# Graph attention layer: probabilities transposed by 32x32 blocks on VectorE and placed by DMA through DRAM

## The diff under test

The probabilities are no longer transposed on TensorE. VectorE transposes each 32x32 block of a graph's probabilities in one instruction (prob_squares), four DMAs a graph write the blocks to DRAM, and one DMA reads them back in the order that pT needs (turn_probs). pT now holds all four graphs, and the MLP's h_f32 lies in the memory of prob, so gelu waits for the block transposes and maxima waits for h_lo. The softmax of all four graphs is done a cycle ahead, attention of the four graphs stands between the up chunks, the down products alternate between banks 6 and 7, and GpSimd takes all of hidden_lo. The last cycle no longer works in halves. The diff, cut to its core:

```diff
-DOWN_BANKS = (6, 6, 7, 6)
-QK_BANKS = (6, 7, 0, 1)
-V_BANKS = (0, 1, 0, 1)
+DOWN_BANKS = (6, 7, 6, 7)
+QK_BANKS = (6, 2, 3, 0)
+V_BANKS = (1, 0, 1, 0)
-UP_BANKS = (2, 3, 4, 5, 2, 3, 6, 6)
+UP_BANKS = (2, 3, 4, 5, 2, 3, 4, 5)
-        h_f32 = sb("h_f32", [P, FC, TOK])
+        pT = sb("pT", [P, G, R, HEADS, S // R])
+        h_f32 = prob[:, :, :, :].rearrange("p g h s -> p (g h s)").rearrange("p (f t) -> p f t", f=FC)
+        prob_blocks = sb("prob_blocks", [P, 2, R, HEADS, S // R])
+        blocks_dram = nc.dram_tensor("blocks_dram", (G, R, S // R, R, HEADS * S // R), F32, kind="Internal").ap()
 # SyncE
+            def turn_probs(i, j, blocks, attended):
+                hold_for(sp, blocks_ok, blocks, sp_passed)
+                wait(sp, pe_pv, attended)
+                for a in range(R):
+                    sp.dma_start(blocks_dram[j, :, :, a, :].rearrange("b k f -> k b f"),
+                                 prob_blocks[a * D:(a + 1) * D, j % 2, :, :, :].rearrange("k b h q -> k b (h q)")
+                                 ).then_inc(blocks_out[j], 16)
+                wait(sp, blocks_out[j], i * 64 + 64)
...
+                sp.dma_start(pT[:, j, :, :, :].rearrange("p a h q -> p (a h q)"),
+                             blocks_dram[j].rearrange("b k a f -> (b k) (a f)")).then_inc(pT_in[j], 16)
 # TensorE
             def values(i, graphs):
                 for j in graphs:
-                    if j < 2:
-                        wait(pe, qk_ok, i * 4 + KC + j + 1)
-                    else:
+                    if j == 1:
+                        wait(pe, qk_ok, i * 4 + 4)
+                    if j >= 2:
                         wait(pe, v_ok, i * 3 + j - 1)
             def attend(i, j):
-                if j == 1 or j == 3:
-                    wait(pe, x2_ok, i * G + j)
-                wait(pe, pT_a_ok, i * G + (j + 1))
-                wait(pe, pT_b_ok, i * G + (j + 1))
+                if j > 0:
+                    wait(pe, x2_ok, i * G + j)
...
+                wait(pe, pT_in[j], i * 16 + 16)
...
-                                         pT[:, h, :], start=True, stop=True)
+                                         pT[:, j, :, h, :], start=True, stop=True)
+            def up_and_attend(i, m, with_next):
+                mlp_up(m, 0)
+                mlp_up(m, 1)
+                wait(pe, y_ok, Y_START + m * G)
+                attend(i, 0)
+                mlp_up(m, 2)
+                project(i, 0)
+                mlp_up(m, 3)
+                attend(i, 1)
+                mlp_up(m, 4)
+                project(i, 1)
+                mlp_up(m, 5)
+                attend(i, 2)
+                mlp_up(m, 6)
+                project(i, 2)
+                if with_next:
+                    transpose_x(i + 1)
+                mlp_up(m, 7)
+                attend(i, 3)
             def cycle(i):
...
+                wait(pe, max_ok, i * G * KC + G * KC)
+                up_and_attend(i, m, True)
+                q_k(i + 1, m, (0,))
+                project(i, 3)
+                q_k(i + 1, m, (1, 2, 3))
+                values(i + 1, (0,))
+                wait(pe, h_ok, m * FC + FC)
                 scores(i + 1, 0)
...
+                values(i + 1, (1, 2, 3))
+                mlp_down(m, 0)
+                scores(i + 1, 1)
                 wait(pe, x2_ok, i * G + G)
+                mlp_down(m, 1)
+                mlp_down(m, 2)
+                wait(pe, v_ok, i * 3 + 6)
+                wait(pe, v3_ok, i + 2)
                 mlp_transpose(i)
+                mlp_down(m, 3)
             def first_cycle():
...
+                q_k(1, None, (0, 1, 2, 3))
+                for j in range(G):
+                    attend(0, j)
+                    project(0, j)
+                values(1, (0,))
                 scores(1, 0)
 # ScalarE
+            def gelu(m, f, blocks=True):
+                wait(act, pe_w1, m * FC + (f + 1))
+                if f % 2 == 0 and blocks:
+                    wait(act, blocks_ok, m * G + G + (f // 2 + 1))
...
+            def softmax(i):
+                exps(i, 0, 0)
+                value(i, 0)
+                exps(i, 0, 1)
+                value(i, 1)
+                exps(i, 1, 0)
+                value(i, 2)
+                exps(i, 1, 1)
+                for j in (2, 3):
+                    for c in range(KC):
+                        exps(i, j, c)
 # VectorE
-            def probs_T(i, j):
-                wait(dve, pe_pT, i * G * KC + (j * KC + KC))
-                dve.tensor_copy(pT[:, R:2 * R, :], ps[:, PT + 1, :].rearrange("p (h q) -> p h q", h=R)).then_inc(pT_b_ok, 1)
+            def prob_squares(i, j):
+                wait(dve, prob_n_ok, i * G * KC + (j + 1) * KC)
+                if j < 2:
+                    wait(dve, blocks_out[j + 2], i * 64)
+                else:
+                    wait(dve, blocks_out[j - 2], i * 64 + 64)
+                dve.transpose(prob_blocks[:, j % 2, :, :, :],
+                              prob[:, j, :, :].rearrange("p h (b k) -> p b h k", b=R)).then_inc(blocks_ok, 1)
+            def softmax(i, m):
+                maxima(i, 0, 0, m)
+                maxima(i, 0, 1, m)
+                maxima(i, 1, 0, m)
+                inverse(i, 0, 0)
+                maxima(i, 1, 1, m)
+                last_value(i)
+                inverse(i, 0, 1)
+                end(m, 0)
+                inverse(i, 1, 0)
+                maxima(i, 2, 0, m)
+                maxima(i, 2, 1, m)
+                prob_squares(i, 0)
+                inverse(i, 1, 1)
+                maxima(i, 3, 0, m)
+                maxima(i, 3, 1, m)
+                end(m, 1)
+                inverse(i, 2, 0)
+                prob_squares(i, 1)
+                inverse(i, 2, 1)
+            def softmax_end(i):
+                inverse(i, 3, 0)
+                prob_squares(i, 2)
                 inverse(i, 3, 1)
             def cycle(i):
                 m = i - 1
+                prob_squares(i, 3)
+                for j in range(G):
+                    ln1_stats(i + 1, j)
+                attn_lo(i, 0)
                 rsqrt(0, i + 1)
                 residual(i, 0)
                 attn_lo(i, 1)
+                residual(i, 1)
+                attn_lo(i, 2)
+                residual(i, 2)
                 lo_T(i + 1, xT_lo, xT_hi, XT, xT_hi_ok, xT_lo_ok)
+                attn_lo(i, 3)
+                residual(i, 3)
+                attention_end(i)
+                softmax(i + 1, m)
+                lo_T(i, x2T_lo, x2T_hi, X2T, x2T_hi_ok, x2T_lo_ok)
+                end(m, 2)
+                softmax_end(i + 1)
+                end(m, 3)
```

More of the change, by code:

```diff
@@ L271, in split_mm, with transpose_group @@
                 return last
-            def transpose_group(src, bank, done, graphs=range(G)):
+            def transpose_group(src, bank, done):
                 for c in range(KC):
-                    for j in graphs:
+                    for j in range(G):
                         last = pe.transpose(ps[:, bank + c, j * P:(j + 1) * P], src[:, j, c * P:(c + 1) * P], ident[:, :])
@@ L282, in transpose_x, with q_k @@
                 wait(pe, x_hat_ok, i * G + G)
+                wait(pe, v_ok, i * 3)
+                wait(pe, v3_ok, i)
                 transpose_group(x_hat, XT, pe_xT)
-            def q_k(i, m):
+            def q_k(i, m, products):
                 wait(pe, xT_hi_ok, i * KC + KC)
-                for b in range(2 * KC):
+                for b in products:
                     n, c = divmod(b, KC)
                     cols = slice(c * P, (c + 1) * P)
[L291 to L294, removed]
+                    if m is not None and b == 0:
+                        wait(pe, y_ok, Y_START + m * G - 1)
+                    if m is not None and b in (1, 2):
+                        wait(pe, h_ok, m * FC + 4 + b)
                     split_mm(ps[:, QK_BANKS[b], :],
@@ L326, in scores, with attend @@
                 last.then_inc(pe_score, 1)
-            def transpose_probs(i, j, with_next):
-                if j == 0:
+            def attend(i, j):
+                if j > 0:
+                    wait(pe, x2_ok, i * G + j)
+                else:
                     wait(pe, v_ok, i * 3 + 3)
                     wait(pe, v3_ok, i + 1)
[L333 to L343, removed]
-                if j == 1 or j == 3:
-                    wait(pe, x2_ok, i * G + j)
-                wait(pe, pT_a_ok, i * G + (j + 1))
-                wait(pe, pT_b_ok, i * G + (j + 1))
+                wait(pe, pT_in[j], i * 16 + 16)
                 for c in range(KC):
@@ L361, in project, with mlp_transpose, mlp_up @@
                                            for k in range(KC)]).then_inc(pe_wo, 1)
[L363 to L371, removed]
+            def mlp_transpose(m):
+                wait(pe, x2_hat_a_ok, m * 2 + 2)
+                wait(pe, x2_hat_b_ok, m * 2 + 2)
+                transpose_group(x2_hat, X2T, pe_x2T)
+            def mlp_up(m, f):
                 cols = slice(f * P, (f + 1) * P)
```

(246 more changed lines are left out.)

344 lines of the change are left out of this document (76 added, 268 removed).

## What the kernel has to compute

```python
nx = _layernorm(x, ln1_g, ln1_b)
q = (nx @ Wq + bq).reshape(B, S, HEADS, HEAD_DIM)      # k and v the same way
scores = jnp.einsum('bqhd,bkhd->bhqk', q, k) / np.sqrt(HEAD_DIM)
scores = jnp.where(adj_mask[:, None, :, :], scores, NEG)
attn = jax.nn.softmax(scores, axis=-1)
out = jnp.einsum('bhqk,bkhd->bqhd', attn, v).reshape(B, S, H)
x = x + (out @ Wo + bo)
nx = _layernorm(x, ln2_g, ln2_b)
return x + jax.nn.gelu(nx @ W1 + b1, approximate=False) @ W2 + b2
```

## The kernel as it stood

| What | Value |
|---|---|
| median of three runs | 798.49 us |
| the profiled execution: own time / span | 797.9 us / 796.1 us |
| TensorE matmul busy | 744.5 us (94%), 6380 instructions |
| ScalarE busy | 551.3 us (69%) |
| VectorE busy | 524.3 us (66%) |
| GpSimd busy | 371.4 us (47%) |
| chain that ended last, by engine | PE 82%, DVE 10%, ACT 3%, issue 3%, DMA 1% |
| share of the chain, probability transposes (L340) | 7% |
| DMA | 29.88 MB, mean 38 GB/s |

### One profiled run, no edit

The page is one execution under the profiler, slowest core; times in us unless marked ns, Lnnn a source line. Parts: engine busy times, 40 slices in busy tenths (PEclk is TensorE's granted clock), DMA queues, the critical chain, the costliest instruction groups (busy, mean ns, idle before and its releaser), DMA issues.

```text
span 796.1 us, 20687 instructions
## 1 busy us (share of the span) xinstructions
PE 744.5 (94%) x6380; PEld 649.5 (82%) x6380; DVE 524.3 (66%) x2393; ACT 551.3 (69%) x1644; POOL 371.4 (47%) x448
## 2 busy tenths in 40 slices
PE   4876999999999999999999999999999999999898
PEld 3765788888888888888888888888888888888788
DVE  5367576757667685766768576676857667685562
ACT  3646676868677686867768686776868677686753
POOL 2246446453454635345463534546353454635241
PEclk9978899999999999999999999999999999999999
DMA  8010011100201010020101102011110101001000
GB/s 254 5 44 14 2 51 33 49 33 13 63 7 49 33 49 33 13 63 7 49 33 49 33 13 63 7 49 33 49 33 13 63 7 49 33 20 33 2 27 28
DMA packets 40467, 29.88 MB, mean 38 GB/s; under 512 B 13312, under 2 KB 40192, under 8 KB 40448
## 3 DMA queue, kind: packets, MB, share of 16 engines
q1 hardware_dynamic: 37360, 29.50, 12.1%
q10 hardware_dynamic: 3088, 0.14, 0.4%
HBM read 21.24 MB, written 8.39 MB: 37 GB/s over the span
## 4 chain that ended last, share of the span: by engine, by line
PE 82%; DVE 10%; ACT 3%; issue 3%; DMA 1%; ACTq 0%; DVEq 0%
PE ps L270 44%; PE ps L340 7%; PE ps L403 6%; PE ps L405 6%; PE ps L404 5%; PE ps L352 5%; PE ps L324 4%; PE ps L277 4%; ACT prob L621 3%; DVE st L768 1%; DMA g2c<-in_L_gnn_ln_g 1%; DVE x L855 1%; DVE y_out L871 1%; PE ps L462 1%; DVE prob L829 1%
## 5 line engine op out<-in xcount | busy, mean ns | idle before, releaser
L1093 POOL TENSOR_TENSOR prob<-prob,inv_sum 128x512 f32<-128x512 f32 x128 | 132.7, 1043 | 297.8 <-DVE inv_sum L837 297.7
L621 ACT ACTIVATE prob<-prob,row_min 128x128 f32<-128x128 f32 x512 | 198.7, 393 | 5.0 <-DVE row_min L829 5.0
L403 PE MATMUL ps<-w_hi,h_hi 128*128 128x256 f32 x512 | 148.6, 290 | 15.8 <-DVE y_out L871 10.0
L405 PE MATMUL ps<-w_hi,h_lo 128*128 128x256 f32 x512 | 144.8, 283 | 2.0 <-DVE h_lo L877 2.0
L404 PE MATMUL ps<-w_lo,h_hi 128*128 128x256 f32 x512 | 144.3, 282 | 0.0
L639 ACT ACTIVATE h_f<-ps,ff_bias 128x512 f32<-128x512 f32 (+1 forms) x136 | 90.1, 662 | 73.6 <-PE ps L270 72.8
L829 DVE CUSTOM_DVE_ANT_0 prob<-ps,mask 128x128 f32<-128x128 f32 x512 | 113.5, 285 | 14.4 <-PE ps L324 13.1
L403 PEld LDWEIGHTS ps<-w_hi,h_hi 128*128 128x128 f32 x512 | 96.6, 189 | 22.2 <-DVE y_out L871 12.8
L270 PE MATMUL ps<-x2T_hi,w_hi 128*128 128x512 f32 (+1 forms) x272 | 111.4, 412 | 1.5 <-ACT h_f L639 0.8
L270 PE MATMUL ps<-x2T_hi,w_lo 128*128 128x512 f32 (+1 forms) x272 | 103.5, 383 | 0.0
L405 PEld LDWEIGHTS ps<-w_hi,h_lo 128*128 128x128 f32 x512 | 96.6, 189 | 2.4 <-DVE h_lo L877 2.4
(11 more groups left out here) (89 smaller groups left out, 1570.0 us busy)
## 6 DMA issues: line engine op xcount, KB each, us to landing
x_in<-in_x SPq DMA_DIRECT2D x16, 512.0 KB, 3.7
x_res<-in_x SPq DMA_DIRECT2D x32, 256.0 KB, 2.7
out<-y_out SPq DMA_DIRECT2D x64, 128.0 KB, 1.7
h_f<-in_L_gnn_W SPq DMA_DIRECT2D x2, 1024.0 KB, 10.2
adj_in<-in_adj SPq DMA_DIRECT2D x16, 64.0 KB, 3.3
stage_a<-in_L_gnn_Wq SPq DMA_DIRECT2D x1, 256.0 KB, 5.3
stage_a<-in_L_gnn_Wk SPq DMA_DIRECT2D x1, 256.0 KB, 7.4
stage_a<-in_L_gnn_Wv SPq DMA_DIRECT2D x1, 256.0 KB, 7.7
```

The costliest lines, as they stand in the source:

```text
L403: pe.matmul(ps[:, bank, 0:H], h_hi[:, f, rows], w2_hi[:, f, :], start=(f == 0), stop=False)
L405: return lambda: pe.matmul(ps[:, bank, 0:H], h_lo[:, f, rows], w2_hi[:, f, :], start=False, stop=(f == FC - 1))
L621: last = act.activation(prob[:, j, h, :], prob[:, j, h, :], ACT.Exp, bias=row_min[:, j, h:h + 1], scale=-1.0, accum_out=row_sum[:, j, h:h ...
L1093: nc.gpsimd.tensor_tensor(prob[:, j, hs, :], prob[:, j, hs, :], inv_sum[:, j, hs].unsqueeze(2).broadcast_to([P, R, S]), ALU.mult).then_inc ...
```

## On the chip

Slower: a run takes 9.5% more time than it did.

The changed kernel takes 874.66 us (median of four runs, 871.35 to 878.67); the kernel before took 798.83 us in the same comparison. The ratio is 1.0953, with a 95% interval of 1.0902 to 1.1004: slower by 76 us.

The account below looks back on a forecast made before the run. The prediction took TensorE to set the pace in the steady state. From 798.5 us it added 17 for the loop and 11 for the start and took off 9 for the end, 817 us; it predicted 815 us, range 772 to 862.

Parts of the forecast that it names:

- The saving: TensorE's loop cycle: 32 fewer transposes save about 3.5 us, alternating down banks about 1 us, giving 41.9 us from 46.4.
- The waits: TensorE in each cycle: 2.1 and 1.2 us before values(2) and values(3), about 2.5 us before project(0).
- The cycle becomes 47.6 us.: Steady loop on TensorE: the new waits take the gain back, so 14 loop cycles lose about 17 us.
- The start: Before the first up chunk: exponentials, DRAM round trip and four attend-project chains add 11 us.
- The end: The last cycle has no softmax left in it, which takes off 9 us.
- The way to the other side: Waits overlap slack counted as work: cycle 43 us, about 752 us, or 775 if half remain; chance of faster 0.31.

## Afterwards

### Why the prediction was wrong

The forecast of slower was right, but the kernel took 874.7 us against a predicted 815 us and a range that ended at 862 us. The main cause of the measured slowdown is in the loop: TensorE waits about 5 us a cycle in two places that the new orders made, before the products of values, for banks that ScalarE empties late, and before project(0), for VectorE's attn_lo(0). It also runs the work behind these waits partly at 1.2 GHz. With both orders put right and all else of the change kept, the kernel took 795.5 us, 0.9966 times before.

- **The saving.** The prediction took 32 transposes (3.5 us) and the waits of the down products (1 us) out of a cycle of 46.4 us, to 41.9 us. This held: those waits fell from 15.9 to 0.5 us in all, and with both orders put right a cycle of 45.22 us had 3.2 us of waits in it, which leaves 42.1 us.
- **The waits.** It estimated 3.3 us for the products of values behind ScalarE's value copies; in the cycle read they were 2.22 + 0.83 us, and 2.7 us a cycle on average. It estimated 2.5 us for project(0) behind VectorE's transpose and statistics; 2.39 us were measured in the cycle read, and 2.2 us on average. Copying the values ahead of the exponentials alone took the kernel to 824.4 us; moving VectorE's attn_lo(0) and residual(0) ahead of the transpose alone took it to 846.0 us. The good fit at project(0) is in part luck: the transpose had first waited 1.46 us for the DRAM writes of an earlier graph, which the prediction had off the path. With four block buffers in place of two the transpose still waited 0.94 us, for GpSimd, project(0) waited 1.84 us, and the kernel took 865.3 us, 0.9 us less a cycle.
- **The step that failed: "The cycle becomes 47.6 us."** It added the waits at their own length and put the clock behind them at nothing. The cycle took 51.14 us, and the clock is the larger part of what was missing. Behind the 2.22 and 0.83 us of waiting the granted clock was 0.57 over 4 us and down products came 0.21 us apart instead of 0.12; around the end of the 2.39 us it was 0.79 over 8 us. Filling the waits with 21 useless 512-column products a cycle, and nothing else, took the kernel to 843.4 us and the cycle to 48.80 us: the low clock cost at least 2.3 us a cycle, some 33 us in all. Set side by side without their waits, a cycle at a granted clock of 0.93 took 45.1 us and one with both orders put right, at 1.00, 42.1 us: by this estimate the clock cost 3.0 us. The loop of the kernel before had no pause over 0.7 us, and from 125 to 728 us its granted clock was 1.00. But ahead of that loop its trace did show the price: behind a wait of 3.38 us the products of a projection started 0.21 us apart, at a granted clock of 0.50. The Trainium skill, TensorE: Matmul & The Clock Gate, section "HAM oscillation — how this bites in real kernels", describes this pattern, pauses that make each following burst start at half rate. The trace agrees in kind, with the clock of 0.57 behind 3.05 us of pauses, though each pause here is shorter than the DMA waits of that section's example.
- **The start.** It was given 11 us and cost 19.6 us. The trace shows TensorE waiting 10.4 us for ff_bias, which VectorE computes only after the block transposes of the first three graphs. The granted clock was 0.50 from 40 to 58 us, 0.64 to 69 us and 0.74 to 84 us, against 0.72, 1.00 and 0.66 before; from 69 us on, the attend and project chains run one after the other. The first loop cycle was long as well, 56.44 us against 49.42 us before. No run took the start apart; with both orders put right it was still 16.5 us, so this part stays open.
- **The end.** It was given 9 us of gain, and 4.7 us came.
- **The way to the other side.** A cycle of 43 us was named as the strongest way to faster. With both orders put right it was 45.64 us on average. In the cycle read there, TensorE still waited 1.6 us for pT, 0.9 us for the maxima and 0.7 us for others. SyncE works the graphs one after the other, with 5.6 us for the graph that was read, which is the likely reason of the waits for pT; no run relieved that queue.

In sum: 14 x (51.14 - 47.6) is 50 us of the miss, 9 us of it in the first loop cycle, 8.6 us come from the start and 4.3 us from the end; the mean cycle before, 46.62 us against the 46.4 us that was used, takes 3 us off again.

### What to carry to other kernels

When TensorE is the limit and runs without a pause, price each new wait at its length and the half-rate work behind it; here waits of 2.39 us and of 2.22 and 0.83 us in a cycle brought at least 2.3 us on top. What the lower clock costs can be read wherever the old kernel paused, also ahead of its loop. Work taken off TensorE pays only if the waits that come with the new order stay short: here the order on the engines that empty PSUM banks decided between 1.095 and 0.997 times before. A chain of write, wait and load on one queue has a throughput of its own, 5.6 us a graph here, to be held against the time in which its results are asked for.

### What the runs showed of the hardware

Adding 294 useless matmuls inside the waits made the kernel faster by 31 us, and the granted clock of its whole run rose from 0.904 to 0.965. A VectorE transpose of 32x32 blocks, 128x1024 float32, took 1.23 us with a strided input, 1.2 ns for each element of a partition. The Trainium skill, Vector Engine (DVE) Microarchitecture Reference, section "3.8 The reshape front-end and per-opcode configuration", says that the block transpose sustains one element a cycle and lane; no run here varied the size, so the fixed part of the 1.23 us is not known.
